# Output tiles as three fp32r products in a two-layer attention kernel, with two output tiles first at the end of an image

## The diff under test

The output projection is computed as the other projections are, from high and low parts in fp32r: high x high, high x low and low x high, twelve matmuls for a tile in place of four in fp32. For that `wo` is split once a layer (it is loaded over `x_in`), and the context once for each image, in eight pieces of 128 x 512: ScalarE writes the high part and adds the values' bias in it, VectorE writes the low part. The parts lie in the memory of `e`, and the residual tiles `x_res` in that of one half of `e_sum`. The values bias is thereby no row any more, and the copies of the values tiles from PSUM move from VectorE to ScalarE. The first unit's exponentials of an image are issued behind the boundary of the image before (`opening`), with VectorE's maxima of the second unit.

```diff
         identity, group_mean, ones = consts[:, 0:P], consts[:, P:2 * P], consts[:, 2 * P:2 * P + D]
-        cols = sb("cols", [P, LAYERS, 6, CT])
-        bias_rows = sb("bias_rows", [P, 3, C])
-        bv_rows, bo_row = (bias_rows[:, 0, :], bias_rows[:, 2, :]), bias_rows[:, 1, :]
+        cols = sb("cols", [P, LAYERS, 7, CT])
+        bo_row = sb("bo_row", [P, C])
         bqs = sb("bqs", [P, LAYERS, CT])
         wv = sb("wv", [P, 2, CT, C], F32R)
-        wo = sb("wo", [P, CT, C])
+        wo = sb("wo", [P, 2, CT, C], F32R)
         w_raw = sb("w_raw", [P, CT * P])
...
         one_rows = sb("one_rows", [P, P], F32R)
-        shift = sb("shift", [P, 2, HALF], F32R)
+        shift = sb("shift", [P, HALF], F32R)
         v = sb("v", [P, KT, C])
+
+        with nc.sbuf_tensor("ctx_parts", [P, 2, CT, T], F32R) as ctx_parts:
+            pass
         e = sb("e", [P, KT, 2, HALF])
         e_sum = sb("e_sum", [P, 2, 2, HALF])
         half_max = sb("half_max", [P, QUERY_TILES, 2, 2])
         neg_max = sb("neg_max", [P, QUERY_TILES, D + 1])
         heads_out = sb("heads_out", [P, CT, T])
-        x_res = sb("x_res", [P, 2, HALF])
+
+        x_res = e_sum[:, 0, :, :]
+        wo_raw = x_in[:, :, :].rearrange("p c (k t) -> p (c k) t", k=CT // 2)
         y_out = sb("y_out", [P, 2, HALF])
...
             def load_res(layer, b, n):
-                sp.wait_ge(out_done.sem, out_done.at(layer, b, max(n - 1, 0)))
+                if n < 2:
+                    sp.wait_ge(l_acc.sem, l_acc.at(layer, b, UNITS - 1))
+                else:
+                    sp.wait_ge(out_done.sem, out_done.at(layer, b, n - 1))
                 source = (x, middle)[layer]
...
             load_w(0, 0, 2)
-            for i, row in enumerate((rows[0][0:1, :], rows[0][1:2, :], rows[1][0:1, :])):
-                sp.dma_start(bias_rows[:, i, :], row.broadcast_to([P, C]))\
-                    .then_inc(rows_in, 16)
-            sp.dma_start(wo[:, :, :], wo_in[0]).then_inc(wo_loaded, 16)
+            sp.dma_start(bo_row[:, :], rows.broadcast_to([P, C])).then_inc(rows_in, 16)
+            sp.dma_start(wo_raw, wo_in[0]).then_inc(wo_loaded, 16)
             load_w(0, 0, 3)
             for layer in range(LAYERS):
                 if layer:
-                    sp.wait_ge(o_acc.sem, o_acc.at(layer, 0, 0))
-                    sp.dma_start(wo[:, :, :], wo_in[layer]).then_inc(wo_loaded, 16)
+                    sp.wait_ge(x_norm.sem, x_norm.at(layer, 0, CT))
+                    sp.dma_start(wo_raw, wo_in[layer]).then_inc(wo_loaded, 16)
                     for ring in range(2):
                         sp.wait_ge(stored[ring].sem, stored[ring].at(layer, 0, 0))
+                sp.wait_ge(wo_low, layer + 1)
                 with sp.Fori(0, B - 1) as b:
...
                     mm = pe.matmul(scores_ps[:, bank + head, :], one_rows[OWN[head], :],
-                                   shift[OWN[head], u % 2, :], start=False, stop=True)
+                                   shift[OWN[head], :], start=False, stop=True)
                 mm.then_inc(s_acc.sem, 1)
...
             def out_tile(layer, b, n):
-                pe.wait_ge(ctx_done.sem, ctx_done.at(layer, b, UNITS - 1 + n // 4))
+                pe.wait_ge(ctx_low.sem, ctx_low.at(layer, b, CT * (n // 4 + 1)))
                 if n < 2:
                     pe.wait_ge(exp_done.sem, exp_done.at(layer, b, KT * UNITS))
                 else:
                     reader = y_done if layer == 0 else out_done
                     pe.wait_ge(reader.sem, reader.at(layer, b, n - 1))
                 for kt in range(CT):
-                    if layer == 0:
-                        lhs, rhs = heads_out[:, kt, columns_of(n)], wo[:, kt, :]
-                    else:
-                        lhs, rhs = wo[:, kt, columns_of(n % CT)], heads_out[:, kt, columns_of(n // CT, HALF)]
-                    mm = pe.matmul(scores_ps[:, 2 + n % 2, :], lhs, rhs, start=kt == 0, stop=kt == CT - 1)
+                    for i, (c_part, w_part) in enumerate(((0, 0), (0, 1), (1, 0))):
+                        if layer == 0:
+                            lhs, rhs = ctx_parts[:, c_part, kt, columns_of(n)], wo[:, w_part, kt, :]
+                        else:
+                            lhs = wo[:, w_part, kt, columns_of(n % CT)]
+                            rhs = ctx_parts[:, c_part, kt, columns_of(n // CT, HALF)]
+                        mm = pe.matmul(scores_ps[:, 2 + n % 2, :], lhs, rhs,
+                                       start=kt == 0 and i == 0, stop=kt == CT - 1 and i == 2)
                 mm.then_inc(o_acc.sem, 1)
...
                 sums(layer, b, UNITS - 1)
-                pe.wait_ge(wo_loaded, 16 * (layer + 1))
+                pe.wait_ge(wo_low, layer + 1)
                 for what, n in BOUNDARY:
...
                 act.wait_ge(mt_acc.sem, mt_acc.at(layer, b, u + 1))
-                nc.scalar.activation(shift[0:TURNED, u % 2, :], max_ps[0:TURNED, TURN_BANK, :], ACT.Copy)\
+                nc.scalar.activation(shift[0:TURNED, :], max_ps[0:TURNED, TURN_BANK, :], ACT.Copy)\
                     .then_inc(shift_done.sem, 1)
 
+            def take_v(layer, b, jt, src):
+                act.wait_ge(v_acc.sem, v_acc.at(layer, b, jt + 1))
+                nc.scalar.activation(v[:, jt, :], src, ACT.Copy).then_inc(v_done.sem, 1)
+
+            def split_wo(layer):
+                act.wait_ge(wo_loaded, 16 * (layer + 1))
+                act.wait_ge(o_acc.sem, o_acc.at(layer, 0, 0))
+                nc.scalar.activation(wo[:, 0, :, :], wo_raw, ACT.Copy).then_inc(wo_high, 1)
+
+            def split_context(layer, b, ct, half):
+                cs = columns_of(half, HALF)
+                act.wait_ge(ctx_done.sem, ctx_done.at(layer, b, 2 * ct + half + 1))
+                if (ct, half) == (0, 0):
+                    act.wait_ge(pv_acc.sem, pv_acc.at(layer, b, UNITS))
+                    act.wait_ge(sum_done.sem, sum_done.at(layer, b, ADDS * UNITS))
+                nc.scalar.activation(ctx_parts[:, 0, ct, cs], heads_out[:, ct, cs], ACT.Identity,
+                                     bias=cols[:, layer, 6, ct:ct + 1]).then_inc(ctx_high.sem, 1)
+
             def exponentials(layer, b, u, jt):
+                if (u, jt) == (0, 0):
+                    act.wait_ge(o_acc.sem, o_acc.at(layer, b, 0))
                 act.wait_ge(s_acc.sem, s_acc.at(layer, b, KT * u + jt + 1))
...
+            def opening(layer, b):
+                for jt in range(KT):
+                    exponentials(layer, b, 0, jt)
+
             def image(layer, b, last=False):
+
                 final = last and layer == LAYERS - 1
                 later = (layer + 1, 0) if last else (layer, b + 1)
                 for u in range(UNITS):
                     follows = (layer, b, u + 1) if u + 1 < UNITS else (*later, 0)
-                    for jt in range(KT):
+                    for jt in range(KT if u else 0):
                         exponentials(layer, b, u, jt)
...
                         take_shift(*follows)
+                    if u == UNITS - 1:
+                        for ct in range(CT):
+                            split_context(layer, b, ct, 0)
                     for i, (kind, *what) in enumerate(TILES[u]):
...
                             split_w(layer, b, i, last)
-                for n in range(OUT_TILES if layer == 0 else 0):
-                    ln_affine(b, n)
+                for ct in range(CT - 1):
+                    split_context(layer, b, ct, 1)
+                for what, n in BOUNDARY:
+                    if what == "v" and not final:
+                        take_v(*later, n, max_ps[:, v_bank(n), :])
+                    if (what, n) == ("v", 0):
+                        split_context(layer, b, CT - 1, 1)
+                    if what == "t" and layer == 0:
+                        ln_affine(b, n)
+                if not final:
+                    opening(*later)
...
             split_q(0, 0, 1, scores_ps[:, 1, :])
+            for jt in range(KT):
+                take_v(0, 0, jt, scores_ps[:, 2 + jt % 2, :])
             take_shift(0, 0, 0)
+            opening(0, 0)
             for layer in range(LAYERS):
+                split_wo(layer)
                 with act.Fori(0, B - 1) as b:
...
-            def take_v(layer, b, jt, src):
-                dve.wait_ge(v_acc.sem, v_acc.at(layer, b, jt + 1))
-                nc.vector.tensor_tensor(v[:, jt, :], src, bv_rows[layer], ALU.add).then_inc(v_done.sem, 1)
+            def split_wo(layer):
+                dve.wait_ge(wo_high, layer + 1)
+                nc.vector.tensor_tensor(wo[:, 1, :, :], wo_raw,
+                                        wo[:, 0, :, :].bitcast(F32), ALU.subtract)\
+                    .then_inc(wo_low, 1)
+
+            def split_context(layer, b, ct, half):
+                cs = columns_of(half, HALF)
+                dve.wait_ge(ctx_high.sem, ctx_high.at(layer, b, CT * half + ct + 1))
+                nc.vector.scalar_tensor_tensor(
```

(46 more changed lines are left out.)

## The computation

```python
# layer 0
x = _group_norm(hidden_states, gn_gamma, gn_beta)
x = x.reshape(B, C, H * W).transpose(0, 2, 1)
q, k, v = x @ wq.T + bq, x @ wk.T + bk, x @ wv.T + bv     # 8 heads of 64
scores = jnp.einsum('bhid,bhjd->bhij', q * scale, k)       # scale 64 ** -0.25
probs = jax.nn.softmax(scores, axis=-1)
ctx = jnp.einsum('bhij,bhjd->bhid', probs, v)
out = _layer_norm(ctx @ wo.T + bo, ln_gamma, ln_beta)
x = out + hidden_states
# layer 1: the same with scale 64 ** -0.5, biases qkv_b and proj_b, and no layer norm
hout = jnp.einsum('oc,bct->bot', proj_w, attn) + proj_b[:, None]
x = hout + xf
```

## The kernel as it stood

| | |
|---|---|
| time, median of 3 runs | 3936.22 us (3935.79 to 3936.71) |
| profiled execution, its own time | 3937.51 us |
| span of the profile | 3935.4 us |
| PE busy | 3878.0 us (99%) |
| DVE busy | 2629.4 us (67%) |
| POOL busy | 2242.0 us (57%) |
| ACT busy | 1679.9 us (43%) |
| PE in the chain that ended last | 96%, of it 11% at the output tiles (L455) |
| granted TensorE clock | 0.999 |

### Profiler output for the unedited kernel

One profiled execution on the slowest core, in us unless ns is written; L12 is line 12 of the kernel. 1 busy time (PEld: TensorE's weight loads), 2 busy tenths in 40 slices (PEclk: granted clock), 3 DMA queues, 4 the chain that ended last, 5 costly groups with the idle time before them and its releaser, 6 DMA issues.

```text
span 3935.4 us, 58931 instructions
## 1 busy us (share of the span) xinstructions
PE 3878.0 (99%) x21312; PEld 2404.2 (61%) x21312; DVE 2629.4 (67%) x2971; ACT 1679.9 (43%) x2050; POOL 2242.0 (57%) x1034
## 2 busy tenths in 40 slices
PE   7999999999999999999999999999999999999999
PEld 5656666566565665656666566665666666566664
DVE  6766767667677676777767567475765747657464
ACT  3444534445344453444534345252452524435242
POOL 2755737557375573755737457373663737647375
PEclk9999999999999999999999999999999999999999
DMA  2012020110201202012020110102102011020101
GB/s 91 22 44 60 28 66 22 43 60 28 66 22 38 65 28 66 22 34 77 30 75 22 54 49 27 65 28 67 33 25 78 22 59 33 33 70 22 51 12 38
DMA packets 124315, 174.83 MB, mean 44 GB/s; under 512 B 8448, under 2 KB 74112, under 8 KB 123648
## 3 DMA queue, kind: packets, MB, share of 16 engines
q1 hardware_dynamic: 124032, 170.88, 13.9%
HBM read 137.29 MB, written 33.55 MB: 43 GB/s over the span
## 4 chain that ended last, share of the span: by engine, by line
PE 96%; DVE 1%; issue 1%; ACT 1%; POOL 0%; DMA 0%; POOLq 0%; SPq 0%; DVEq 0%; ACTq 0%
PE scores_ps L428 22%; PE scores_ps L414 19%; PE max_ps L338 18%; PE scores_ps L455 11%; PE max_ps L356 8%; PE max_ps L369 6%; PE scores_ps L417 6%; PE scores_ps L439 3%; PE max_ps L386 2%; PE scores_ps L465 1%; PE scores_ps L356 1%; DVE half_max L760 0%; POOL e_sum L955 0%; ACT shift L598 0%; ACT heads_out L609 0%
## 5 line engine op out<-in xcount | busy, mean ns | idle before, releaser
L955 POOL TENSOR_TENSOR e_sum<-e_sum,e 128x1024 f32<-128x1024 f32 x768 | 1858.0, 2419 | 66.5
L604 ACT ACTIVATE e<-scores_ps 128x1024 f32<-128x1024 f32 x1024 | 1051.4, 1027 | 657.4 <-PE scores_ps L417 595.3
L760 DVE TENSOR_REDUCE half_max<-max_ps 128x2 f32<-128x1024 f32 x1024 | 1207.2, 1221 | 94.2 <-PE max_ps L369 80.4
L952 POOL TENSOR_TENSOR e_sum<-e 128x1024 f32<-128x1024 f32 x128 | 307.4, 2401 | 1257.8 <-ACT e L604 1257.8
L428 PE MATMUL scores_ps<-e,v 128*64 128x512 f32 x4096 | 901.5, 592 | 0.0
L338 PE MATMUL max_ps<-xn,wqk 128*128 128x512 f32 x3048 | 725.0, 394 | 6.8 <-issue 6.1
L428 PEld LDWEIGHTS scores_ps<-e,v 128*64 128x64 f32 x4096 | 293.2, 137 | 580.9 <-issue 574.9
L338 PEld LDWEIGHTS max_ps<-xn,wqk 128*128 128x128 f32 x3048 | 564.5, 188 | 123.4 <-issue 6.2
L414 PE MATMUL scores_ps<-q_high_t,k_high_t 64*128 64x512 f32 x2048 | 458.0, 432 | 21.2 <-ACT shift L598 15.4
L772 DVE RECIPROCAL scores_ps<-scores_ps 128x512 f32<-128x512 f32 x128 | 429.5, 3356 | 22.3 <-PE scores_ps L439 22.3
L369 PE MATMUL max_ps<-k_high_t,q_high_t 64*128 64x512 f32 x2048 | 421.3, 393 | 7.6 <-DVE half_max L760 7.3
(11 more groups left out here) (83 smaller groups left out, 2987.6 us busy)
## 6 DMA issues: line engine op xcount, KB each, us to landing
w_raw<-in_wqk SPq DMA_DIRECT2D x128, 256.0 KB, 2.7
x_in<-middle SPq DMA_DIRECT2D x64, 512.0 KB, 4.3
x_in<-in_x SPq DMA_DIRECT2D x56, 512.0 KB, 4.2
x_res<-in_x SPq DMA_DIRECT2D x64, 256.0 KB, 3.0
middle<-y_out SPq DMA_DIRECT2D x64, 256.0 KB, 2.4
x_res<-middle SPq DMA_DIRECT2D x64, 256.0 KB, 3.1
out<-y_out SPq DMA_DIRECT2D x64, 256.0 KB, 2.1
heads_out<-in_x SPq DMA_DIRECT2D x4, 512.0 KB, 5.1
```

The lines of the kernel that those rows point to most:

```text
L604: nc.scalar.activation(e[:, jt, :, :], scores_ps[:, score_banks(jt):score_banks(jt) + 2, :], ACT.Exp)\
L760: nc.vector.tensor_reduce(half_max[:, it, :, half], max_ps[:, bank:bank + 2, :], AX_X, ALU.max, negate=True)\
L952: nc.gpsimd.tensor_tensor(total, e[:, 0, :, :], e[:, 1, :, :], ALU.add).then_inc(sum_done.sem, 1)
L955: nc.gpsimd.tensor_tensor(total, total, e[:, jt, :, :], ALU.add).then_inc(sum_done.sem, 1)
```

## A guess before measuring

The prediction took TensorE to set the time: 118 us of waits lost less 90 us saved on output tiles gave 28 us more, so 3964 us was expected, with a range of 3938 to 3998 us.

## Timing with the edit

The edit cost 1.4% of the run time.

The kernel took 3991.93 us (median of 4 runs, 3989.48 to 3993.26) against 3936.47 us before (4 runs): 55.5 us more, a ratio of 1.0139 with a 95% interval of 1.0122 to 1.0157. The profiled execution took 3992.93 us, its span is 3990.9 us.

What follows compares the result with a forecast made beforehand.

Steps and rivals of the forecast that it cites:

- the expected 28 us: Whole kernel: net slowdown from waits lost less output-tile time saved, 28 us more; slower by over 0.2% had chance 0.82.
- 118 us of waits: Image boundaries: TensorE loses 8.1 us an image in layer 0 and 6.6 us in layer 1, 118 us in all.
- 90 us of cheaper tiles: Output projection: 0.70 us saved for each of 128 tiles, 90 us in all or 5.6 us an image.
- an output tile would cost 2.73 us in place of 3.43 us: TensorE's output tiles: twelve fp32r instructions take about 2.73 us, like a values tile, where eight instructions took 3.43 us.
- the context can't be split before GpSimd's last sum: Image boundary: the parts lie where e lay, so ScalarE can't split before 748.2 us; output tile 0 waits 3.8 us.
- VectorE's low parts queue behind the q and k splits: Image boundary: q and k splits end near 752.8 us, VectorE's four low parts behind them near 755.6 us.
- the last split, held behind the copy of values tile 0: Image boundary: ScalarE's late split delays VectorE's reading of output tile 0, so output tile 2 loses another 2.8 us.
- about 3907 us: Strongest way to the other side: second wait hidden, last split not held, only about 3.8 us lost an image.
- the first turn in layer 0 would wait 1.5 us more: Layer 0 boundary: the first turn waits for VectorE's late chain, 2.2 us a tile and the norm, some 1.5 us more.
- what makes it wait is lost: TensorE's stream: whatever makes TensorE wait is lost time, put at 118 us in all.

## Looking back

### Why the prediction was right in direction and short in size

The measured cause of the slowdown: TensorE, which never waited for the output tiles before, waits there twice an image for the split context, 98.3 us in all, and runs at half clock behind the first wait (3.5 to 4.2 us in fifteen images) every time and behind nine of the fifteen second ones of 2.8 us, 44 to 47 us in all; cheaper output tiles give back about 80 to 90 us. Direction and place were forecast rightly (3991.9 us is within 3938 to 3998); the expected 28 us (118 us of waits less 90 us of cheaper tiles) were 55.5.

- **That an output tile would cost 2.73 us in place of 3.43 us was right.** In the trace after, one takes 2.72 us. The saving was counted in full in both layers, and that held in layer 1 only: with two values tiles put in front, which takes the waits away, a boundary in layer 1 took 45.1 us (from the last sums to the first scores) against 50.6 before, 5.5 us less, but in layer 0 about 52 against 55, 3 us less, of which about 1 us is short waits of that order's own. In layer 0 a shorter output tile ends before VectorE has normed the tokens of the turn behind it: output tiles before such a turn take 3.05 us (790.97 to 794.02), 0.33 us of it waiting, for VectorE ends the norm at 793.96 (793.42 + 0.54). In the changed kernel that is three times an image (four with the values tiles in front), 8 us (0.33 x 3 x 8) that the sum of the prediction lacked.
- **That the context can't be split before GpSimd's last sum, and VectorE's low parts queue behind the q and k splits, was right to 0.2 us.** It was worked out as 3.8 us for output tile 0 (its own two times, 755.6 and 751.9, give 3.7), and is 3.6 us, 56.0 us in 16 images.
- **That the last split, held behind the copy of values tile 0, would hold up output tile 2 by 2.8 us was right.** It is 2.77 us in layer 0 and 2.83 us in layer 1 (0.2 us in the last image), 42.3 us in all. With that split put ahead of the copy the kernel took 3927.9 us, 64 us less. For this case the prediction had named about 3907 us; the half clock behind the wait that is left, some 36 us, had no term in that sum.
- **That the first turn in layer 0 would wait 1.5 us more was right in place and too large.** The list of waits has it in three of eight images, 1.0 us each, 3.0 us in all: those in which the half clock did not follow the second wait. In the others the tile in front is itself slow (3.99 us in place of 2.72, from 776.77 to 780.76) and covers most of it. With the waits filled by unused matmuls, and the clock full, the turn waits 1.0 us in each of the eight.
- **The step that failed: "what makes it wait is lost", taken as the wait's own length.** The prediction priced the waits at their length and had no term for the clock. Behind a wait the granted clock was 0.51 to 0.64 for a few us, and the mean fell from 0.999 to 0.988, 48 to 50 us not granted against 4. In the kernel before with nothing but a wait of 4.6 us put in front of output tile 0, 73.2 us of waits cost 107.0 us and the clock fell to 0.988. With the changed kernel's waits filled by unused matmuls the clock was 1.000 and the kernel took 3959.6 us, 32 us less, with more work in it. The Trainium skill, TensorE: Matmul & The Clock Gate, section "HAM oscillation — how this bites in real kernels", says that a pause between bursts of matmuls can drop the clock to half and that this costs half of the time spent throttled. The traces agree: the two tiles behind the first wait took 7.16 us and not 5.44, 1.72 us more, and the two windows of 2 us over them (granted clock 0.64 and 0.51) have 1.70 us not granted.
- **One gain was not foreseen.** Outside the boundaries, from the start to the last image's last sums, the kernel takes 3096 us against 3107 before, 11 us less. Before, in layer 0, VectorE's first maximum of an image began at 808.59, 1.2 us after its matmul (806.95 + 0.43); after, it begins at once (821.45 behind 821.41). This row of TensorE's waits before (us in total, times, longest) has no counterpart after; it is 7.3 of the 11 us:

```profile
PE max_ps L369 <- DVE half_max L760: 7.3, 9, 1.2
```

The maxima of that unit are now issued ahead of the end of the loop over images; that this is why was argued from the code and not tried alone.

In one sum: 98 us of waits + 46 us of clock + 11 us of short waits at the turns (8 + 3) - 90 us of output tiles - 11 us outside the boundaries = 54 us, against 55.5 measured. The clock term is the middle of two readings and good to about 3 us. That the time still fell within the range was helped by errors that offset each other: against the forecast the clock added 46 us and the 0.33 us waits 8, while the waits came out 17 us shorter than the 118 forecast and 11 us were gained outside.

### What to carry to other kernels

On the engine that bounds a kernel, price a new wait as its length plus what the clock does behind it: here waits of 2.8 to 4.6 us cost on average about half as much again as they lasted. So work that another engine must prepare is best placed behind independent work in the bounding engine's own list; with two values tiles moved ahead of the output tiles the same change took 3861.6 us in place of 3991.9. And where a trace shows no wait for an excess, compare the same instruction's start-to-start time before and behind a gap, with the granted clock of that stretch.

### What the runs showed of the hardware

- Waits of TensorE as short as 2.8 us could bring the half clock, but not each did. With the changed kernel it came behind nine of the fifteen waits of that length. Two tiles behind the second wait in layer 1 took 7.14 us in one image (2524.50 to 2531.64) and in another 5.55 us (2769.60 to 2775.15), near the undisturbed 5.44.
- The length of the slow stretch varied as well: behind a first wait of 3.6 us the two output tiles took 7.16 us in one image and 8.25 us in another (from 1014.76), in the same execution. In the kernel before with the wait of 4.6 us they took 8.1 to 9.6 us, against 6.6.
- Once the half clock followed shorter pauses. In the kernel before, behind pauses of 0.61, 0.34 and 1.15 us between 805 and 812.5 us, the granted clock was 0.70, 0.50 and 0.95 in the three windows of 2 us from 812 on.
